# Two fused transformer layers on eight cores: keys and queries in quadrants, pair-wise row maxima, residual in PSUM, another order

## The chip, the cores and the metric

The kernel runs on all 8 cores of one Trainium2 chip. Each core takes 2 of the 16 sequences (128 tokens of 128 features) through both layers; nothing passes between cores. The metric is device time in microseconds (us) of the slowest core, median of the runs.

## The reference

Layer 0 is a post-norm layer with biases, layer 1 a pre-norm RMS layer with masks. All attention has 16 heads of width 8. Cut to what matters:

```python
# layer 0
t2 = mha(x, x, x, sa_w*, sa_b*);        x = layernorm(x + t2, n1_g, n1_b)
t2 = mha(x, ctx, ctx, ca_w*, ca_b*);    x = layernorm(x + t2, n2_g, n2_b)
t2 = moe(x)   # 8 experts 128 -> 512 -> 128, relu, top-2 of softmax(x @ r_w + r_b)
x = layernorm(x + t2, n3_g, n3_b)
# layer 1
xn = rmsnorm(x, norm1_w); h = x + mha(xn, xn, xn, tgt_mask)
hn = rmsnorm(h, norm2_w); h = h + mha(hn, ctx, ctx, src_mask)
hn = rmsnorm(h, norm3_w); out = h + moe_ffn(hn)   # shared expert + 8 experts, silu, top-2
# mha, per head: softmax(mask(q @ k.T / sqrt(8))) @ v, heads joined, @ wo
```

Every attention here uses a scale of HD^-0.5 (HD = 8).

## The kernel before

**Tiles.** A core has two sequences, b = 0 and b = 1, and each has its own SBUF tiles and four PSUM banks of 128x512 floats: SC0, SC1, OB and TB. Four attention stages (st = 0, 1 for layer 0 self and cross, st = 2, 3 for layer 1) and two expert blocks run per sequence. Everything is float32; the score matmuls run on values cut in a high part and a rest (fp32r), so that q_hi x (k_hi + k_lo) plus q_lo x k_hi gives the score.

**One stage of one sequence.** `kproj` projects keys (SC0, 128 rows: the features of half the heads twice) and values (SC1). ACT writes KHM, DVE writes AB = keys minus KHM, so that AB holds the high part in partitions 0 to 63 and the rest in 64 to 127. `ka` (DVE) and `kc` (POOL) make A, four copies of AB, each masked to the heads of one c. `kb` (POOL) copies the lower half of A to KB, whose upper half holds constant ones that pick a shift row. `qproj` fills TB; ACT copies it twice (QH in fp32r, QF in full), DVE makes the two masked copies QA of QH (`qa`), POOL takes the difference QL and two masked copies of it into QB (`ql`). Then four score tiles of 128x512 (`s1`, g = 0..3, query-major), a row maximum of each (`mx`, DVE), the negated maxima NM (`nm`), their transpose (`nt`, PE), its copy into rows of QB, one quadrant by ACT (`sc`) and one by DVE (`sd`). `s2` computes the scores again, key-major and with the shift inside the matmul; ACT takes the exponential (`ex`), PE multiplies with the values (`av`). OT is filled by DVE (`ot0`) and ACT (`ot1`), transposed back in four (`tk`), normalised (`nr`, DVE), transposed (`hb`), copied (`at`), multiplied with wo into OB (`op`). `rs` (DVE) adds the residual X and takes the norm's statistics, `pw` (POOL) raises them to -0.5, `yn` (DVE) scales, `fm` transposes, `ns` (ACT) writes the features XT that the next `qproj` reads. In st = 2, 3 masks are added by bf16 matmuls.

**Experts.** `h` is one hidden block (4 matmuls of 128x128, in SC0 or SC1), `hr` its activation, `hs` (layer 1, DVE) completes silu, `y` is one output block (in TB or OB), `ad` (DVE) adds it to X times its gate. `rank` and `gates` choose the two experts. `j1` and `j2` are the layer norm and the RMS statistics between the layers.

**Order.** The string ORDER (lines 91 to 146) lists all pieces once, as name.b.st (or name.b.layer.expert). Each engine runs through the list and issues only what is its own, so ORDER sets each engine's queue; an engine waits in that order for semaphores and never passes a waiting instruction. `keep_clock` issues bf16 matmuls without use ahead of four points of each stage of layer 0 (L348).

**DMA.** SP issues all loads at the start, in the order of use; the last weights land long before the layer that reads them. Each sequence's output goes out when its last `ad` is done, b = 0 first.

## Time and profile before

| | us |
|---|---|
| median of 3 runs | 161.45 (160.71 to 161.5) |
| profiled execution, its own time | 160.65 |
| its span, first to last instruction, slowest core (core 6) | 158.9 |
| spans of the eight cores | 155.9 to 158.9 |
| busy: PE, PE weight load | 145.9 (92%), 120.0 (76%) |
| busy: DVE, ACT, POOL | 104.5 (66%), 76.4 (48%), 48.6 (31%) |

The 1.75 us between span and time are outside the instructions. A PE that is shown busy is not a PE at its peak: a matmul's shown length holds its latency, and the matmuls without use count too. What PE must do is read better from back-to-back blocks in the chain of waits (an `h` or `y` block is 0.89 us there, two of its lines in the list).

### The profile page before, as it was taken

The page shows a single profiled execution, that of the slowest core. Times are in us where ns is not written, and L with a number is a line of the kernel's source. Part 1 is how long each engine was busy: PE and PEld are TensorE (multiplying, and loading weights), DVE is VectorE, ACT ScalarE, POOL GpSimd, SP SyncE. Part 2 cuts the span into 40 slices and gives each one's busy share as a digit, 9 for nine tenths or more (in the row PEclk, how much of TensorE's full clock was granted, in tenths as well). Part 3 has the DMA queues.
Part 4 walks back from the last instruction along what each step waited for, and adds up shares of the span by engine and source line. Part 5 has one row for each costly group of instructions (what it writes and reads, how often), then busy time and mean ns, then how long its engine had stood idle before and what let it go on. Part 6 is the DMA issues. An engine that isn't in the chain of part 4 may idle for free.

```text
span 158.9 us, 3414 instructions; the slowest of 8 cores (155.9 to 158.9 us)
## 1 busy us (share of the span) xinstructions
PE 145.9 (92%) x1218; PEld 120.0 (76%) x1218; DVE 104.5 (66%) x320; ACT 76.4 (48%) x209; POOL 48.6 (31%) x94
## 2 busy tenths in 40 slices
PE   6997799979999999999999939999689999999993
PEld 1954566646578999999997717696458899999993
DVE  0459785695957542663776798684897764757563
ACT  3644356548355665648537503637408334424330
POOL 4575706839230030110902189201750010000000
PEclk9999999999999999999999995999999999999999
DMA  5999999899950000000000000000000000000001
GB/s 141 166 232 268 248 333 239 288 322 308 319 192 5 0 0 0 4 0 0 4 2 0 0 2 4 0 0 4 0 0 0 6 0 0 0 4 0 0 4 33
DMA packets 7088, 12.42 MB, mean 78 GB/s; under 512 B 920, under 2 KB 2080, under 8 KB 7072
## 3 DMA queue, kind: packets, MB, share of 16 engines
q1 hardware_dynamic: 6784, 12.13, 27.1%
q8 instruction: 10, 0.16, 0.4%
q10 hardware_dynamic: 288, 0.08, 0.2%
q14 instruction: 6, 0.05, 0.1%
HBM read 12.07 MB, written 0.13 MB: 77 GB/s over the span
## 4 chain that ended last, share of the span: by engine, by line
PE 79%; DVE 12%; issue 3%; DMA 2%; ACT 1%
PE SC L530 20%; PE TB L550 10%; PE OB L550 9%; DVE MX L786 6%; PE SC L468 5%; PE SC L470 4%; PE OB L481 3%; PE TB L378 3%; PE SC L409 3%; PE SC L465 3%; PE SC L363 2%; DMA XF<-x_feat 2%; PE TB L493 2%; PE TB L348 2%; PE SC L348 2%
## 5 line engine op out<-in xcount | busy, mean ns | idle before, releaser
L1087 POOL TENSOR_TENSOR RD<-RE,EXPN 128x1 f32<-128x1 f32 x12 | 6.6, 550 | 61.3 <-DVE RE L857 34.9
L666 ACT ACTIVATE PT<-SC 128x512 f32<-128x512 f32 x32 | 18.7, 597 | 12.8 <-PE SC L470 12.3
L702 ACT ACTIVATE HT<-SC,CV 128x128 f32<-128x128 f32 x64 | 18.1, 368 | 10.7 <-PE SC L530 7.2
L468 PE MATMUL SC<-QA,A 128*128 128x256 f32 x64 | 21.1, 354 | 2.2 <-ACT QB L657 1.0
L786 DVE TENSOR_REDUCE MX<-SC 128x4 f32<-128x512 f32 x24 | 16.1, 686 | 4.1 <-PE SC L409 3.7
L530 PE MATMUL SC<-XT,W1b 128*128 128x128 f32 x144 | 18.2, 276 | 0.1
L530 PEld LDWEIGHTS SC<-XT,W1b 128*128 128x128 f32 x144 | 17.1, 192 | 0.5 <-issue 0.5
L707 ACT ACTIVATE HT<-SC 128x512 f32<-128x512 f32 x18 | 10.5, 597 | 14.3 <-PE TB L550 7.2
L971 DVE SCALAR_TENSOR_TENSOR HT<-HT,SC 128x512 f32<-128x512 f32 x18 | 12.2, 684 | 7.7 <-ACT HT L707 7.5
L530 PE MATMUL SC<-XT,W1a 128*128 128x128 f32 x128 | 16.9, 278 | 0.0
L470 PE MATMUL SC<-QB,KB 128*128 128x256 f32 x64 | 16.6, 283 | 0.0
L468 PEld LDWEIGHTS SC<-QA,A 128*128 128x128 f32 x64 | 12.5, 195 | 4.5 <-issue 2.0
L530 PEld LDWEIGHTS SC<-XT,W1a 128*128 128x128 f32 x128 | 15.4, 192 | 0.6 <-issue 0.2
L1048 POOL TENSOR_SCALAR A<-AB,CV 128x256 fp32r<-128x256 f32 x24 | 11.7, 502 | 10.9 <-DVE AB L753 10.0
L470 PEld LDWEIGHTS SC<-QB,KB 128*128 128x128 f32 x64 | 12.4, 193 | 0.5
L409 PE MATMUL SC<-A,QA 128*128 128x512 f32 x24 | 12.1, 539 | 0.7 <-DVE MX L786 0.3
L780 DVE TENSOR_SCALAR QA<-QH,CV 128x256 fp32r<-128x256 f32 x16 | 9.3, 619 | 3.4 <-ACT QH L646 3.0
L550 PE MATMUL TB<-W2b,HT 128*128 128x128 f32 x80 | 10.6, 277 | 0.0
L550 PEld LDWEIGHTS TB<-W2b,HT 128*128 128x128 f32 x80 | 9.6, 192 | 0.2 <-issue 0.2
L683 ACT ACTIVATE XT<-OB,CV 128x128 f32<-128x128 f32 x10 | 4.0, 405 | 11.3 <-PE OB L511 11.2
L657 ACT ACTIVATE QB<-TB 32x128 fp32r<-32x128 f32 x16 | 4.3, 268 | 10.0 <-PE TB L433 9.5
L988 DVE SCALAR_TENSOR_TENSOR X<-OB,G,X 128x128 f32<-128x128 f32 x16 | 5.5, 349 | 5.4 <-PE OB L550 4.8
(149 smaller groups left out, 300.8 us busy)
## 6 DMA issues: line engine op xcount, KB each, us to landing
W1b<-w SPq DMA_DIRECT2D x9, 256.0 KB, 6.9
...
MI<-masks SPq DMA_DIRECT2D x1, 512.0 KB, 10.6
...
```

Of the source, the lines that this page charges most:

```text
L409: pe.matmul(o[:], QA[b][:, a, j, :], A[b][:, a], start=st < 2, stop=True, skip_group_check=True).then_inc(s1[b], 1)
L468: pe.matmul(half, A[b][:, a, 2 * c2 + cc, :], QA[b][:, a], start=st < 2, stop=False, skip_group_check=True)
L470: i = pe.matmul(half, KB[b][:, a, 2 * c2 + cc, :], QB[b][:, a], start=False, stop=True, skip_group_check=True)
L530: i = pe.matmul(SC[x % 2][b][:, c * S:(c + 1) * S], W1[l][:, e, c * 128:(c + 1) * 128], XT[(1, 4)[l]][b][:], start=True, stop=True)
L550: i = pe.matmul(y_bank(b, x), HT[x % 2][b][:, c, :], W2[l][:, e, c, :], start=c == 0, stop=c == HC - 1, skip_group_check=True)
L666: act.activation(PT[b][:, u, :], s2_bank(b, u)[:], ACT.Exp).then_inc(ex[b], 1)
L702: i = act.activation(HT[x % 2][b][:, c, :], SC[x % 2][b][:, c * S:(c + 1) * S], ACT.Relu, bias=B1[:, e, c:c + 1])
L707: act.activation(HT[x % 2][b][:].rearrange("p c t -> p (c t)"), SC[x % 2][b][:], ACT.Tanh, scale=0.5).then_inc(th[b], 1)
L780: i = dve.tensor_scalar(QA[b][:, :, j, :], QH[b][:], col(QM + j), None, ALU.mult)
L786: dve.tensor_reduce(MX[b][:, a, j, :], s1_bank(b, g)[:].rearrange("p (c k) -> p c k", c=CS), AX.X, ALU.max).then_inc(mx[b], 1)
L971: dve.scalar_tensor_tensor(HT[x % 2][b][:].rearrange("p c t -> p (c t)"), HT[x % 2][b][:].rearrange("p c t -> p (c t)"), 1.0, SC[x % 2][b] ...
L1048: i = pool.tensor_scalar(A[b][:, :, c, :], AB[b][:], col(CM + c), 1.0, ALU.mult, ALU.mult)
```

## The change

- **Quadrants of 32.** `twice` duplicates the features by 32, not by 64: partitions 0 to 31 and 64 to 95 hold high parts, 32 to 63 and 96 to 127 the rest. The heads of j = 0 are now in partitions 0 to 63, those of j = 1 in 64 to 127.
- **Query copies without masks.** QA of j is copied by ACT straight from PSUM, 64 partitions only; the other half of the tile is zero from one memset at the start. DVE's `qa` is gone, and so are QH and QL. POOL's `ql` is two subtractions of 32 partitions, straight into QB. 1/sqrt(8) is applied in the exponential.
- **Key copies.** KB = AB x mask + ones is made straight from AB, four pieces of 128x256: by POOL (`kb`), and in st = 0, 2 two of the four by ACT (`kx`). It no longer waits for A.
- **Maxima.** The four banks are one PSUM tile P; `mx` reduces two banks (1024 columns) at once, twice per stage instead of four times.
- **Shift rows.** Both quadrant copies (`sc`, `sd`) are ACT's.
- **Norms.** In st = 0, 1 a matmul of X with the identity puts the residual in OB (`ri`), `op` adds to it, and statistics and scaling read PSUM. The RMS sum takes its epsilon from a 129th column. `j1`/`j2` need one operation less between the two powers.
- **`tk` in two halves**, after `ot0` and `ot1`; the values' copy `va` stands ahead of `ab`; `keep_clock` calls (as many as before in number and size) are pieces of ORDER (`w0` to `w3`); `masks` (the tiles MZ, MA and MF, once) moves from the first expert block into stage 1; the list ORDER is a new one.

```diff
-kproj.0.0 qproj.0.0 kh.0.0 qproj.1.0 kproj.1.0 qh.0.0 ab.0.0 qf.0.0 va.0.0 kc.0.0 qa.0.0 qh.1.0
+kproj.0.0 kproj.1.0 va.0.0 kh.0.0 qproj.0.0 va.1.0 kh.1.0 qproj.1.0 ab.0.0 qh.0.0 w0.0 ka.0.0
...
+        P = [ctx.enter_context(nc.psum_tensor(f"P_{b}", [128, 4 * 512], F32)) for b in range(NB)]
+        OB, SC, TB = banks(0), [banks(1), banks(2)], banks(3)
...
+            def residual_in(b, st):
...
+                pe.matmul(OB[b][:, D:2 * D], ID, X[b][:], start=True, stop=False,
+                          skip_group_check=True)
...
+            def queries_hi(b, st):
+
+                act.wait_ge(qp[b], st + 1)
+                for j in range(JS):
+                    rows = slice(HALF * j, HALF * (j + 1))
+                    if st < 2:
+                        for a in range(2):
+                            n = query_bias(st, a)
+                            i = act.activation(QA[b][rows, a, j, :], TB[b][rows, a * S:(a + 1) * S],
+                                               ACT.Identity, bias=CV[rows, n:n + 1])
+                    else:
+                        i = act.activation(QA[b][rows, :, j, :], TB[b][rows, 0:2 * S]
+                                           .rearrange("p (a t) -> p a t", a=2), ACT.Copy)
+                i.then_inc(qh[b], 1)
...
+            def keys_shift_rows(b, st):
+
+                act.wait_ge(ab[b], st + 1)
+                for c in range(2, CS):
+                    i = act.activation(KB[b][:, :, c, :], AB[b][:], ACT.Identity, scale=col(HM + c),
+                                       bias=col(SM + c))
+                i.then_inc(kx[b], 1)
...
-            def queries_hi(b, st):
-                dve.wait_ge(qh[b], st + 1)
-                for j in range(JS):
-                    i = dve.tensor_scalar(QA[b][:, :, j, :], QH[b][:], col(QM + j), None, ALU.mult)
-                i.then_inc(qa[b], 1)
...
+            def row_max(b, st, a):
+                dve.wait_ge(s1[b], 4 * st + 2 * a + 2)
+                src = P[b][:, 512 * (1 - a):512 * (3 - a)]
+                dve.tensor_reduce(MX[b][:, a, :], src.rearrange("p (h k) -> p h k", h=JS * CS),
                                   AX.X, ALU.max).then_inc(mx[b], 1)
...
-                dve.tensor_tensor(dst[:], OB[b][:, D:2 * D], X[b][:], ALU.add).then_inc(ln[b], 1)
                 if st < 2:
-                    dve.wait_ge(ln[b], k + 1)
-                    moments(b, dst[:], k + 1)
...
+                    moments(b, OB[b][:, D:2 * D], k)
...
+                for c in range(CS if st % 2 else 2):
+                    i = pool.tensor_scalar(KB[b][:, :, c, :], AB[b][:], col(HM + c), col(SM + c),
+                                           ALU.mult, ALU.add)
+                i.then_inc(kb[b], 1)
```

**ACT at the start of the program.** Tiles end in _0 or _1 for the sequence; QB rows are the shift copies, PT the exponentials. Before:

```order
L633 ACTIVATE KHM_0<-SC0_0,CB,CV 128x128 x2
L646 ACTIVATE QH_0<-TB_0,CB 128x128 x2
L646 ACTIVATE QF_0<-TB_0,CB 128x128 x2
L646 ACTIVATE QH_1<-TB_1,CB 128x128 x2
L646 ACTIVATE QF_1<-TB_1,CB 128x128 x2
L633 ACTIVATE KHM_1<-SC0_1,CB,CV 128x128 x2
L657 ACTIVATE QB_0<-TB_0 32x128
```

And with the change:

```order
L631 ACTIVATE KHM_0<-P_0,CV 128x128 x2
L631 ACTIVATE KHM_1<-P_1,CV 128x128 x2
L647 ACTIVATE QA_0<-P_0,CV 64x128 x4
L670 ACTIVATE KB_0<-AB_0,CV 128x2x128 x2
L659 ACTIVATE QF_0<-P_0,CV 128x128 x2
L621 ACTIVATE IDB<-CV 128x128
L670 ACTIVATE KB_1<-AB_1,CV 128x2x128 x2
L647 ACTIVATE QA_1<-P_1,CV 64x128 x4
L659 ACTIVATE QF_1<-P_1,CV 128x128 x2
L677 ACTIVATE QB_0<-P_0 32x128
L687 ACTIVATE QB_0<-P_0 32x128
```

The first shift copy of sequence 0 had 12 activations of keys and queries ahead of it, now 21 instructions.

**POOL between stage 0 and stage 1**, from sequence 1's stage 0 on. Before:

```order
L1060 TENSOR_SCALAR QB_1<-QL_1,CV 64x2x128 x2
L1087 TENSOR_TENSOR RD_0<-RE_0,EXPN 128x1
L1048 TENSOR_SCALAR A_0<-AB_0,CV 128x2x128 x4
L1094 TENSOR_TENSOR YG_0<-YN_0,RV 128x128
L1097 TENSOR_TENSOR X_0<-YG_0,BS 128x128
L1069 TENSOR_SCALAR KB_0<-A_0 64x1024
```

And with the change:

```order
L1068 TENSOR_TENSOR QB_1<-QF_1,QA_1 32x2x128 x2
L1078 TENSOR_SCALAR KB_0<-AB_0,CV 128x2x128 x4
L1096 TENSOR_TENSOR RD_0<-RE_0,EXPN 128x1
L1058 TENSOR_SCALAR A_0<-AB_0,CV 128x2x128 x4
L1058 TENSOR_SCALAR A_1<-AB_1,CV 128x2x128 x4
L1096 TENSOR_TENSOR RD_1<-RE_1,EXPN 128x1
```

Four key copies now stand ahead of sequence 0's power (RD_0), and eight ahead of sequence 1's (RD_1).

**DVE in stage 2 of sequence 1**, with stage 3 of sequence 0 behind it. Before:

```order
L786 TENSOR_REDUCE MX_1<-OB_1 128x4
L810 CAST QB_1<-TB_1 32x128
L786 TENSOR_REDUCE MX_1<-SC0_1 128x4
L780 TENSOR_SCALAR QA_0<-QH_0,CV 128x2x128 x2
L798 TENSOR_SCALAR NM_1<-MX_1,MF 128x2x4
L803 TENSOR_SCALAR CA_1<-NM_1 128x2x4
L810 CAST QB_1<-TB_1 32x128
L786 TENSOR_REDUCE MX_0<-SC0_0 128x4
```

And with the change:

```order
L810 TENSOR_REDUCE MX_1<-P_1 128x8
L823 TENSOR_SCALAR NM_1<-MX_1,MF 128x2x4
L828 TENSOR_SCALAR CA_1<-NM_1 128x2x4
L810 TENSOR_REDUCE MX_0<-P_0 128x8
```

The query masks of sequence 0 and the shift copies no longer stand in DVE's queue around sequence 1's second set of maxima.

## Rows read from the trace of the kernel before

**Rows 1.** The page, groups of instructions: busy us, mean ns | idle before, releaser.
```profile
L1087 POOL TENSOR_TENSOR RD<-RE,EXPN 128x1 f32<-128x1 f32 x12 | 6.6, 550 | 61.3 <-DVE RE L857 34.9
```
**Rows 2.** Windows: start:end, length, busy us (instructions) PE, PEld, DVE, ACT, POOL, clock, DMA.
```profile
10.60:30.20 19.60, 16.95 (x145) 10.94 (x143) 14.45 (x38) 9.37 (x23) 10.24 (x20) 1.00 0.97 271
84.00:100.00 16.00, 13.29 (x100) 9.83 (x99) 12.70 (x40) 7.54 (x19) 9.57 (x16) 0.89 0.01 2
```
**Rows 3.** The chain of waits that ended last: start us, us, what.
```profile
47.33 0.99 PE SC L530 x8
...
82.41 0.89 PE OB L550 x8
...
124.70 1.09 PE TB L550 x8
```
**Rows 4.** Groups by form: line, engine, tiles, shapes xcount, busy us, mean ns.
```profile
L786 DVE TENSOR_REDUCE MX<-SC 128x4 f32<-128x512 f32 x24 | 16.1, 686 | 4.1 <-PE SC L409 3.7
L780 DVE TENSOR_SCALAR QA<-QH,CV 128x256 fp32r<-128x256 f32 x16 | 9.3, 619 | 3.4 <-ACT QH L646 3.0 <-ACT QH L650 0.3
L1056 POOL TENSOR_TENSOR QL<-QF,QH 64x256 f32<-64x256 f32 x8 | 5.9, 735 | 0.8 <-ACT QF L646 0.8
L810 DVE CAST QB<-TB 32x128 fp32r<-32x128 f32 x16 | 4.7, 297 | 2.8 <-PE TB L433 2.4
L657 ACT ACTIVATE QB<-TB 32x128 fp32r<-32x128 f32 x16 | 4.3, 268 | 10.0 <-PE TB L433 9.5
L637 ACT ACTIVATE KHM<-SC,CV 128x256 fp32r<-128x256 f32 x4 | 1.9, 477 | 0.9 <-PE SC L363 0.9
L650 ACT ACTIVATE QH<-TB 128x256 fp32r<-128x256 f32 x4 | 1.6, 390 | 1.6 <-PE TB L378 1.6
```
**Rows 5.** Timeline, stages 0 and 1: start us, us, engine, line, operation [idle before].
```profile
7.82 0.64 ACT L646 ACTIVATE QH<-TB,CB 128x128 fp32r<-128x128 f32 x2
...
13.84 0.35 PE L468 MATMUL SC<-QA,A 128*128 128x256 f32 x1 [0.25 <-DVE QB L810]
...
16.51 1.04 POOL L1069 TENSOR_SCALAR KB<-A 64x1024 fp32r<-64x1024 f32 x1 [0.16 <-POOL A L1048]
16.57 1.87 DVE L780 TENSOR_SCALAR QA<-QH,CV 128x256 fp32r<-128x256 f32 x2
...
18.70 0.70 PE L409 MATMUL SC<-A,QA 128*128 128x512 f32 x2 [0.21 <-DVE QA L780]
...
30.23 0.70 PE L409 MATMUL SC<-A,QA 128*128 128x512 f32 x2 [0.18 <-issue]
...
50.26 0.49 DVE L910 TENSOR_SCALAR MZ<-MI 128x256 f32<-128x256 int32 x2
...
52.44 0.17 DVE L926 TENSOR_TENSOR MF<-MF 128x4 f32<-128x4 f32 x1
```
**Rows 6.** Timeline, junction of the layers, then stages 2 and 3.
```profile
83.75 0.29 DVE L853 BATCH_NORM_STATS2 BN<-X 128x6 f32<-128x128 f32 x1
...
88.02 0.33 PE L511 MATMUL OB<-CV,YN 128*128 128x128 f32 x1 [0.23 <-DVE YN L903]
...
91.35 0.82 DVE L780 TENSOR_SCALAR QA<-QH,CV 128x256 fp32r<-128x256 f32 x2
...
92.73 0.38 PE L408 MATMUL SC<-MA,IDB 128*128 128x512 bf16 x1 [1.35 <-DVE VA L775]
...
95.78 1.84 POOL L1048 TENSOR_SCALAR A<-AB,CV 128x256 fp32r<-128x256 f32 x4
...
97.66 0.63 PE L465 MATMUL SC<-MA,IDB 128*128 128x512 bf16 x1
...
98.33 1.30 DVE L780 TENSOR_SCALAR QA<-QH,CV 128x256 fp32r<-128x256 f32 x2 [0.25 <-ACT QH L650]
...
113.35 1.50 DVE L780 TENSOR_SCALAR QA<-QH,CV 128x256 fp32r<-128x256 f32 x2
...
114.95 0.38 PE L408 MATMUL SC<-MA,IDB 128*128 128x512 bf16 x1 [0.48 <-issue]
```

More of the change, by code:

```diff
@@ L196, in two_layers @@
         BEF = RV[:, R_BEF:].rearrange("p (i j) -> p i j", i=NE)
-        X = each("X", [128, D])
+        XE = each("X", [128, D + 1])
+        X = [t[:, 0:D] for t in XE]
         XT = [each(f"XT{i}", [128, S]) for i in range(5)]
@@ L484, in values, with token_major @@
                 i.then_inc(av[b], 1)
[L486 to L492 removed]
+            def token_major(b, half, st):
+                if half == 0:
+                    pe.wait_ge(ot0[b], st + 1)
+                    if st >= 2:
+                        pe.wait_ge(cw[b], st - 1)
+                else:
+                    pe.wait_ge(ot1[b], st + 1)
+                for u in (2 * half, 2 * half + 1):
                     i = pe.transpose(TB[b][:, u * S:(u + 1) * S], OT[b][:, u, :], ID)
                 i.then_inc(tk[b], 1)
+            def residual_in(b, st):
+                pe.wait_ge(ot0[b], st + 1)
+                if st == 0:
+                    pe.wait_ge(x0, 1)
+                else:
+                    pe.wait_ge(xg[b], 1)
+                pe.matmul(OB[b][:, D:2 * D], ID, X[b][:], start=True, stop=False,
+                          skip_group_check=True)
             def heads_back(b, st):
                 pe.wait_ge(an[b], st + 1)
[L498 removed]
+                pe.matmul(OB[b][:, 0:D], AN[b][:], ID, start=st >= 2, stop=True, is_transpose=True,
+                          skip_group_check=True).then_inc(hb[b], 1)
             def out_proj(b, st):
                 pe.wait_ge(at_[b], st + 1)
[L502 to L503 removed]
+                pe.matmul(OB[b][:, D:2 * D], AT[b][:], WA[st][:, OW_:OW_ + D], start=st >= 2,
+                          stop=True, skip_group_check=True).then_inc(op[b], 1)
             def feature_major(b, i):
[L506 to L509 removed]
                 pe.wait_ge(yn[b], i + 1)
@@ L611, in _ @@
             act.wait_ge(cols_in, 16)
-            act.wait_ge(c_act, 1)
-            for a in range(2):
-                act.activation(CB[:, 4 * a:4 * a + 2], col(key_bias(a, 0), 2), ACT.Copy,
-                               scale=col(LO)).then_inc(c_act, 1)
-                act.activation(CB[:, 4 * a + 2:4 * a + 4], col(query_bias(a, 0), 2), ACT.Copy,
-                               scale=SCALE).then_inc(c_act, 1)
-            act.wait_ge(c_act, 5)
+            act.wait_ge(c_one, 2)
             def mask_identity():
@@ L652, in queries @@
-                i.then_inc(done, 1)
+                    for a in range(2):
+                        i = act.activation(QF[b][:, a, :], TB[b][:, a * S:(a + 1) * S],
+                                           ACT.Identity, bias=col(query_bias(st, a)))
+                else:
+                    i = act.activation(QF[b][:].rearrange("p a t -> p (a t)"), TB[b][:, 0:2 * S],
+                                       ACT.Copy)
+                i.then_inc(qf[b], 1)
+            def keys_shift_rows(b, st):
[4 more added lines that the diff above has]
+                i.then_inc(kx[b], 1)
@@ L1136 @@
     in_r = np.array([h * HD + d for h in R_HEADS for d in range(HD)])
-    twice = lambda v: np.concatenate([v[..., h * HALF:(h + 1) * HALF] for h in (0, 0, 1, 1)], -1)
+    twice = lambda v: np.concatenate([v[..., h * 32:(h + 1) * 32] for h in (0, 0, 1, 1, 2, 2, 3, 3)],
+                                     -1)
+    p = np.arange(128)
     stages = []
```

333 lines of the change are left out of this document (151 added, 182 removed).

## The prediction

> **What bounds the kernel now.** I read the chain of waits first, to see which engine the end hangs on at what time. It falls into five parts. From the first matmul to 47.33 both sequences are in their attention stages 0 and 1. From 47.33 to about 83.3 (the last output block of layer 0, 82.41 plus 0.89) PE goes from expert block to expert block. Then stages 2 and 3 until sequence 1's last values at 124.7, and from there the blocks of layer 1 stand back to back to the end, at 0.89 us each [rows 3]. So the expert parts are PE's own work, the same before and after, and the change can win only in the two attention parts, of 43 and 41.4 us.
>
> What PE waits for there is the second question. The windows show DVE busy for 14.45 of 19.6 us and for 12.70 of 16.0 us, ACT for 9.37 and 7.54 of the same [rows 2]. DVE is the engine that others queue behind. The timeline shows how: before a stage's scores DVE makes two masked query copies, 0.82 us for both when alone, 1.87 when POOL copies keys at the same time [rows 5, 6]; the scores of sequence 1 wait for them at 18.70, and at 114.95 they start just behind the pair of 1.50 [rows 5, 6]. PE itself idles 2.7 of the 16.0 us from 84 on, and its mean granted clock of 0.89 means 3.5 us at the lower of the two levels (1.2 GHz, not 2.4), worth up to 1.8 us of PE's work: together 2.7 to 4.5 us [rows 2]. Over the 41.4 us that makes 7 to 11 by the same rate; the later part is denser, so I take 8 to 9 as the most that can be won there.
>
> **Part by part, by engine.** DVE loses 16 query masks (9.3 us in all) and 16 shift copies (4.7) [rows 4]. Its 32 maxima of 0.686 become 16 over 1024 columns. No row shows the long one. From 128 columns at 0.297 to 512 at 0.686 a column costs 1.0 ns [rows 4], so 1024 are 1.2; the bounds are 1.1 and 1.37 (twice the short one). All 16 are 19.3 against 21.9: 2.6 less. In latency it is nothing: before, the first pair took 1.37 from the end of the first score tile; now 1.2 from the end of the second, some 0.25 later. With some 1.5 of residual and norm steps DVE is 18 us lighter.
>
> ACT gets those shift copies at 0.268 each, 4.3 us [rows 4]. The queries' copies to QA are four of 64x128 in stages 0, 1 (a pair of 128x128 took 0.64, so 1.28 for four instead of 0.64) [rows 5] and two of 0.39 instead of one in stages 2, 3 [rows 4]: +4.1 in all. The eight key copies with ones (`kx`) have no row; the nearest are 0.390 without a pointer and 0.477 with one [rows 4], so 0.39 to 0.6, and I take 0.48, nearest in form: 3.8. ACT is 12 us heavier, 76 to 88.
>
> POOL's key copy KB was one of 1.04 us; four direct ones are 1.84 by the same form's row [rows 5, 6]. In stages 1, 3 this is +0.8 four times; in stages 0, 2 two copies of 0.92, and two subtractions of 0.735 replace 1.7 of query work [rows 4]. POOL is about 2 us heavier, but its queue counts more than its load, below. PE gets four residual matmuls (0.22 each, filling gaps), and the same number of useless ones. The two larger memsets at the start lie ahead of POOL's wait for constants, and cost nothing.
>
> A page of the Trainium skill speaks against moving copies from DVE to ACT: "ScalarE: Activation LUTs", section "Rules for kernel authors", gives simple arithmetic to VectorE. For the shift copy the row says otherwise, 0.268 on ACT against 0.297 on DVE [rows 4]. By that rule the slower rival below would be the likely one.
>
> **Stages 0 and 1: 1.5 us won.** I followed both sequences through the queues of the new order, with the durations above. The start: both key projections now stand ahead of the first query projection, which ends, by my estimate, near 8.1. Then ACT has 8 QA copies and 4 QF at 0.32, 4 key copies at 0.48, the identity and two shift copies, 6.5 us, ahead of the first `s2`: 14.6 against 13.84 before [rows 5], 0.8 later. In return sequence 1's first scores no longer wait until 18.70 [rows 5]; they need POOL's masked keys and ACT's queries, both ready near 14.0: 4.7 earlier. Between stage 0 and 1 POOL has four key copies (1.84) ahead of sequence 0's power of 0.55 [rows 1, 6], and eight ahead of sequence 1's. The statistics come 1.3 us before POOL is free, so the gain that the sequence has from an idle DVE goes there: stage 1's scores at 30.0 against 30.23 [rows 5]. Sequence 1 keeps some 3 of its 4.7. In stage 1 the mask tiles (2.3 us of DVE, from 50.26 to 52.61 [rows 5]) now stand in front of the second shift of sequence 0; before, DVE had that time free under expert blocks. I get the first expert block at 46.9 against 47.33, 0.4 earlier, and what is left then of sequence 1's attention work on PE is 1.1 us, not 2.2. Together 1.5. Bounds: 4 won if POOL's order does not bind, 1 lost if ACT's queue holds up the exponentials as it does at the start.
>
> **Junction: 1.0 won.** From the statistics at 83.75 to the transpose at 88.02 it is 4.27 us [rows 6]. Of five DVE operations between and behind the first power two remain; three go, each about 0.33 from start to start (the nearest row is 0.297 plus a semaphore [rows 4]). For sequence 0 the same is hidden under sequence 1's blocks. Bounds 0.5 and 1.4.
>
> **Stages 2 and 3 of sequence 1: 3.5 won.** (a) Its scores at 92.73 waited for DVE, which did masks of keys and queries and the values in a row; now POOL's own four copies bind, almost as late: 0.4. (b) From these scores to `s2` at 97.66 it is 4.93 [rows 6]. POOL's queue there is now a power, four masked keys of sequence 0 and two subtractions, 0.55 + 1.84 + 1.47 = 3.9, with its starts 4.2: 0.7. (c) At 98.33 sequence 0's query masks, 1.30, stood ahead of sequence 1's second NM in DVE's queue [rows 6]; they are gone: 1.3. (d) At 113.35 the 1.50 of query masks [rows 6] become one further ACT copy of 0.39: 1.1. Sum 3.5. Bounds: 1 (c and d half taken up by ACT, where exponentials of the other sequence stand ahead) and 6 (the 8 to 9 us of PE's waits, less the junction and what no step touches).
>
> Of (d) the Trainium skill, "SBUF — State Buffer", section "Who interferes with whom", says that DVE and GpSimd take turns on a shared port, a whole instruction at a time, and that ACT waits for nobody. The 1.87 against 0.82 fits. By it the copies on ACT keep their 0.39 whatever POOL does; my sum takes the same value.
>
> **End: 0.4 lost.** The last `ad` is now sequence 0's, and SP sends sequence 0's output first, so sequence 1's is issued behind it, one DMA issue after the last addition. Bounds 0 and 1.
>
> **Sum.** 1.5 + 1.0 + 3.5 - 0.4 = 5.6. The profiled execution took 160.65, so 155.05 for it; the median of the runs is 0.8 above that execution, so 155.9.
>
> **Rivals.** (1) *ACT becomes the engine in front.* It gets 12.2 us of copies. Where one stands ahead of an exponential that PE waits for, it costs in full. At the start 0.8 shows so. If over half of the 12.2 land there, the 5.6 are gone; at two thirds, 8.1, the kernel is at 161.45 + 8.1 - 5.6 = 164. For it: both sequences now run in step, so both exponentials and copies come at once. Against: ACT is busy only 48% and 47% of the two windows [rows 2], and some 62% with its share of the 12.2 over the 84 us of both parts. Chance 0.11. (2) *The wait only changes its engine.* POOL's key copies ahead of each power and ahead of `ql` bind wherever DVE did; stages 0 and 1 win nothing, (a), (b) and half of (c), (d) go: 1.0 + 1.2 - 0.4 = 1.8 is left, less 1 us if the mask tiles delay stage 1 in full: 0.8 to 1.8 won, 159.7 to 160.7. Chance 0.13, half of it within the 0.5% that is about what can be told from no change. (3) *The gaps close further.* Two sequences in step fill each other's waits, 4 in the first part and 6 in the later one: 161.45 - 10.6 = 150.9 at most, around 152. Chance 0.12. (4) *The clock.* A gap of PE longer than before, with no useless matmuls in stages 2, 3, puts a stretch at the lower level. It cost up to 1.8 us where it happened [rows 2]; a second one would take back that much, and the present one gone would give it. It changes no sign alone; it is in the width.
>
> **How the numbers follow.** Forecast (153 to 159.5): 0.64. Rivals 0.11, 0.13, 0.12. Faster by over 0.5% (below 160.6) is the forecast, rival 3 and half of rival 2: 0.82; within 0.5%: 0.07; slower: 0.11. The range takes the forecast, most of rival 2 and half of rival 3: 151.8 to 160.9.
>
> **What would show it.** In the profile of the changed kernel: DVE near 86 us busy and ACT near 88; a maximum near 1.2 us; the first `s2` matmul near 14.6 and sequence 1's first scores near 14; POOL's power of sequence 0 behind four key copies at 26; first expert block near 47 with hardly any attention work behind it; last block of layer 0 near 81.8; junction 3.3 us; from there to the last values of sequence 1 some 37 us instead of 41.4. Wrong if ACT is what PE waits for in most rows of the waits, if maxima take over 1.4 us, or if the expert blocks no longer stand back to back.

## The result, and the profile after

| | before | the change |
|---|---|---|
| median of the runs, us | 161.08 (159.31 to 161.5) | 164.41 (163.93 to 164.59) |
| ratio, 95% interval | | 1.0223 (1.0141 to 1.0305) |
| profiled execution: time; slowest span | 160.65; 158.9 | 164.38; 162.6 (core 1) |
| busy DVE, ACT, POOL | 104.5, 76.4, 48.6 | 87.9, 88.9, 51.2 |

The change is 2.2% slower; 3.4% faster was forecast. Ratios here and below leave out executions in which the cores of one half of the chip ran longer at a lower clock, so that a plain median can lie above its ratio.

The page of the changed kernel, busy times and chain of waits:

```profile
PE 148.7 (91%) x1226; PEld 119.8 (74%) x1226; DVE 87.9 (54%) x259; ACT 88.9 (55%) x241; POOL 51.2 (31%) x105
...
PE 78%; DVE 7%; issue 5%; ACT 3%; DMA 3%; POOL 2%; SPq 0%; POOLq 0%
```

The loads came as forecast (86 and 88). So the error is not in how much work went where. The groups by form, of the rows that answer to [rows 4]:

```profile
L810 DVE TENSOR_REDUCE MX<-P 128x8 f32<-128x1024 f32 x16 | 19.5, 1222 | 5.9 <-PE P L409 5.6
...
L1078 POOL TENSOR_SCALAR KB<-AB,CV 128x256 fp32r<-128x256 f32 x24 | 14.1, 594 | 19.0 <-DVE AB L779 13.8 <-DVE AB L783 5.0
...
L1068 POOL TENSOR_TENSOR QB<-QF,QA 32x256 fp32r<-32x256 f32 x16 | 11.5, 721 | 2.1 <-ACT QF L662 1.5
...
L670 ACT ACTIVATE KB<-AB,CV 128x256 fp32r<-128x256 f32 x8 | 4.4, 596 | 0.1
L687 ACT ACTIVATE QB<-P 32x128 fp32r<-32x128 f32 x16 | 4.3, 270 | 0.4
...
L497 PE MATMUL P<-X,CV 128*128 128x128 f32 x8 | 1.6, 287 | 0.0
```

The two windows of [rows 2], on core 1:

```profile
10.60:30.20 19.60, 17.95 (x155) 11.38 (x153) 10.27 (x23) 13.94 (x37) 10.91 (x22) 1.00 0.96 275
84.00:100.00 16.00, 13.65 (x103) 9.82 (x101) 9.84 (x32) 8.54 (x22) 7.60 (x15) 0.89 0.01 2
```

DVE fell from 14.45 to 10.27 and from 12.70 to 9.84 us; PE's idle time in the second fell only from 2.7 to 2.35, at the same clock of 0.89. The chain answers to [rows 3]:

```profile
50.62 0.99 PE P L531 x8
...
84.13 1.01 PE P L551 x8
...
88.30 4.95 issue
93.31 1.26 POOL KB L1078 x2
94.57 0.95 POOL A L1058 x2
...
128.17 1.09 PE P L531 x8
```

The first expert block starts at 50.62 (47.33 before), the last of layer 0 ends near 85.1 (83.3). Behind the junction POOL's key copies are in the chain, where DVE's were.

To compare more than one core, I took the start of each piece on PE in all eight cores of a profiled execution; the table holds the medians of eight (us); for the last block of layer 0 and the last values it is their end. A stretch is worked out as the difference of two rows.

| | before | change | difference of the stretch that ends here |
|---|---|---|---|
| first scores, sequence 0 | 8.85 | 10.05 | +1.2 |
| its first `s2` | 12.25 | 14.22 | +0.8 |
| its scores, stage 1 | 28.56 | 30.72 | +0.2 |
| first expert block | 45.53 | 48.77 | +1.1 |
| end of layer 0's last block | 81.65 | 83.42 | -1.5 |
| `fm.1.2`, sequence 1 behind the junction | 86.37 | 88.26 | +0.1 |
| its scores, stage 2 | 91.18 | 94.05 | +1.0 |
| its `s2`, stage 2 | 96.19 | 99.39 | +0.3 |
| `fm.1.3` | 109.42 | 112.17 | -0.5 |
| its scores, stage 3 | 113.06 | 114.66 | -1.1 |
| its last values | 123.01 | 126.28 | +1.7 |
| end of the span | 157.19 | 160.68 | +0.2 |

The clock explains little of the 3.5 us that these stretches add up to. The mean granted clock of the eight cores was 0.968 to 1.000 before and 0.979 to 1.000 with the change; from 84 to 100 us four cores had 0.89 before and six with the change, the others 1.00.

**Layer 0.** The timeline of core 1, in which [rows 5] has its answers:

```profile
6.24 1.19 PE L370 MATMUL P<-XF,WA 128*128 128x128 f32 x4 [0.83 <-DMA XF<-x_feat]
...
13.96 0.50 PE L409 MATMUL P<-A,QA 128*128 128x512 f32 x1 [1.08 <-DVE MX L810]
...
26.20 2.15 POOL L1078 TENSOR_SCALAR KB<-AB,CV 128x256 fp32r<-128x256 f32 x4 [8.35 <-DVE AB L779]
28.32 0.56 POOL L1096 TENSOR_TENSOR RD<-RE,EXPN 128x1 f32<-128x1 f32 x1
28.92 0.41 DVE L879 TENSOR_SCALAR YN<-P,MV,RD 128x128 f32<-128x128 f32 x1 [2.27 <-POOL RD L1096]
...
29.39 0.33 PE L512 MATMUL P<-CV,YN 128*128 128x128 f32 x1
...
32.46 0.97 PE L409 MATMUL P<-A,QA 128*128 128x512 f32 x3
...
36.19 0.52 DVE L924 TENSOR_SCALAR MZ<-MI 128x256 f32<-128x256 int32 x2
...
38.58 0.16 DVE L819 TENSOR_SCALAR NM<-MX 128x8 fp32r<-128x8 f32 x1
```

PE waits for sequence 1's input at 6.24, ahead of sequence 0's query projection. At 13.96 the fourth score tile waits 1.08 us for a maximum. The power stands behind four key copies of 2.15, the masks ahead of a negated maximum.

**Junction and stages 2, 3** (answers to [rows 6]):

```profile
85.56 0.29 DVE L870 BATCH_NORM_STATS2 BN<-X 128x6 f32<-128x128 f32 x1
...
87.75 0.55 POOL L1096 TENSOR_TENSOR RD<-RE,EXPN 128x1 f32<-128x1 f32 x1 [0.80 <-DVE SQ L865]
...
88.70 0.42 DVE L835 COPY OT<-P 128x256 f32<-128x256 f32 x1 [0.74 <-PE P L473]
...
89.04 0.28 DVE L917 TENSOR_SCALAR YN<-X,RD 128x128 f32<-128x128 f32 x1
...
89.97 0.27 PE L512 MATMUL P<-CV,YN 128*128 128x128 f32 x1
...
93.31 1.26 POOL L1078 TENSOR_SCALAR KB<-AB,CV 128x256 fp32r<-128x256 f32 x2 [5.01 <-DVE AB L783]
...
94.55 0.95 POOL L1058 TENSOR_SCALAR A<-AB,CV 128x256 fp32r<-128x256 f32 x2
...
95.61 0.52 PE L408 MATMUL P<-MA,IDB 128*128 128x512 bf16 x1 [1.24 <-POOL A L1058]
```

The second power is done at 88.30. The scaling YN could start then, but stands behind sequence 0's value copy in DVE's queue, which waits for PE; the transpose stands behind sequence 0's own work on PE. So the junction is 4.41 us, and was 4.27.

### The profile page after: what moved, and what is told of

Same layout as the page of the kernel before. It is cut to its first block, busy times and chain, and to the rows that moved or that the text cites. A ratio compares the mean times of both kernels' runs of the same rounds, so it can differ in the third digit from the quotient of the medians.

```text
span 162.6 us, 3411 instructions; the slowest of 8 cores (159.6 to 162.6 us)
## 1 busy us (share of the span) xinstructions
PE 148.7 (91%) x1226; PEld 119.8 (74%) x1226; DVE 87.9 (54%) x259; ACT 88.9 (55%) x241; POOL 51.2 (31%) x105
## 4 chain that ended last, share of the span: by engine, by line
PE 78%; DVE 7%; issue 5%; ACT 3%; DMA 3%; POOL 2%; SPq 0%; POOLq 0%
PE P L531 19%; PE P L551 19%; PE P L355 5%; PE P L473 5%; PE P L460 4%; DVE MX L810 4%; PE P L409 4%; PE P L462 4%; PE P L385 3%; DMA XF<-x_feat 3%; PE P L408 3%; PE P L487 2%; PE P L457 2%; PE P L370 2%; PE P L433 1%
## 5 line engine op out<-in xcount | busy, mean ns | idle before, releaser
L692 ACT ACTIVATE PT<-P 128x512 f32<-128x512 f32 x32 | 19.1, 597 | 12.0 <-PE P L462 11.7
L729 ACT ACTIVATE HT<-P,CV 128x128 f32<-128x128 f32 x64 | 18.1, 370 | 10.9 <-PE P L551 8.1
L810 DVE TENSOR_REDUCE MX<-P 128x8 f32<-128x1024 f32 x16 | 19.5, 1222 | 5.9 <-PE P L409 5.6
L734 ACT ACTIVATE HT<-P 128x512 f32<-128x512 f32 x18 | 10.8, 597 | 18.8 <-PE P L531 9.9
L460 PE MATMUL P<-QA,A 128*128 128x256 f32 x64 | 20.7, 346 | 0.2 <-issue 0.2
L531 PE MATMUL P<-XT,W1b 128*128 128x128 f32 x144 | 18.8, 277 | 0.0
L409 PE MATMUL P<-A,QA 128*128 128x512 f32 x32 | 16.5, 555 | 2.3 <-DVE MX L810 2.2
L551 PE MATMUL P<-W2b,HT 128*128 128x128 f32 x144 | 18.2, 275 | 0.0
L531 PEld LDWEIGHTS P<-XT,W1b 128*128 128x128 f32 x144 | 17.3, 192 | 0.2 <-issue 0.2
L551 PEld LDWEIGHTS P<-W2b,HT 128*128 128x128 f32 x144 | 17.1, 192 | 0.0
L531 PE MATMUL P<-XT,W1a 128*128 128x128 f32 x128 | 16.9, 276 | 0.0
L551 PE MATMUL P<-W2a,HT 128*128 128x128 f32 x128 | 16.9, 277 | 0.0
## 6 DMA issues: line engine op xcount, KB each, us to landing
WA<-att_w SPq DMA_DIRECT2D x3, 384.0 KB, 10.8
```

The source lines that it names most:

```text
L409: pe.matmul(o[:], QA[b][:, a, j, :], A[b][:, a], start=st < 2, stop=True, skip_group_check=True).then_inc(s1[b], 1)
L460: pe.matmul(half, A[b][:, a, 2 * c2 + cc, :], QA[b][:, a], start=st < 2, stop=False, skip_group_check=True)
L531: i = pe.matmul(SC[x % 2][b][:, c * S:(c + 1) * S], W1[l][:, e, c * 128:(c + 1) * 128], XT[(1, 4)[l]][b][:], start=True, stop=True)
L551: i = pe.matmul(y_bank(b, x), HT[x % 2][b][:, c, :], W2[l][:, e, c, :], start=c == 0, stop=c == HC - 1, skip_group_check=True)
L692: act.activation(PT[b][:, u, :], s2_bank(b, u)[:], ACT.Exp, scale=SCALE).then_inc(ex[b], 1)
L729: i = act.activation(HT[x % 2][b][:, c, :], SC[x % 2][b][:, c * S:(c + 1) * S], ACT.Relu, bias=B1[:, e, c:c + 1])
```

## The experiments

**1 and 2. Edits alone, order alone.** The code of one kernel with the other's list of pieces.

```diff
 # 1: the changed code
-kproj.0.0 kproj.1.0 va.0.0 kh.0.0 qproj.0.0 va.1.0 kh.1.0 qproj.1.0 ab.0.0 qh.0.0 w0.0 ka.0.0
+kproj.0.0 qproj.0.0 kh.0.0 qproj.1.0 kproj.1.0 qh.0.0 ab.0.0 kx.0.0 qf.0.0 va.0.0 kc.0.0 qh.1.0
...
```

> The changed code (quadrant rows, shift copies and copies of queries on ACT, two-bank maxima, ones added in the key copies, residual as a matmul) issued in the order of work of the kernel before; nothing of the computation is left out. Before: 161.1 us, the change: 164.4. Theory ORDER (the edits win what the sum said, about 3 to 5 us, and the new order loses it again by what it queues ahead of the powers, the negated maxima and the first query copies): 156.5 to 159. Theory EDITS (the heavier ACT, 88.9 us against 76.4, and POOL's longer key copies cost on the chain of waits themselves): 163 or more, and VectorE's 17 us less of busy time show nowhere. In between, 160 to 162: the edits are neutral on this path and the whole loss of 3.3 us is the order's.

> The code of the kernel before, issued in the changed kernel's order of work (the query copies with the ones stand right behind their Q0 copy, the clock-holding matmuls where the change has them); nothing of the computation is left out. Theory ORDER: the order alone costs 3 to 6 us, so 164.5 to 167, with the first scores of sequence 1 in the first layer as early as in the change (about 15 us) and the powers of the norms late behind POOL's key copies. Theory EDITS: the order alone is within 1 us of 161.1.

Measured: 169.88 us, ratio 1.0576 (1.0539 to 1.0613), and 178.48, ratio 1.1105 (1.1055 to 1.1154). Experiment 1 lies in the open range of EDITS (163 or more), but 2 should then have stayed within 1 us of 161.1; ORDER misses both. Each half alone is far slower than the pair: the order was made for the edits. Part of both losses is the clock, of which the cores had 0.959 to 0.979 in 1 and 0.942 to 0.971 in 2. "The edits win and the order loses" is wrong, and so is the opposite. What follows is a search for places, within the changed kernel.

**3 and 4. Two suspected places in layer 0.**

```diff
 # 3: the power ahead of the key copies
-... kb.0.1 w1.0.1 av.1.0.3 w3.0.0 ot1.1.0 kproj.1.1 pw.0.0 tk1.1.0 kc.0.1 yn.0.0
+... w1.0.1 av.1.0.3 w3.0.0 ot1.1.0 kproj.1.1 pw.0.0 tk1.1.0 kc.0.1 kb.0.1 yn.0.0
 # 4: the masks behind the first gates
-... kb.1.1 masks.0 s2.0.1.0
+... gates.0.0 masks.0 pw.1.1
```

> The changed kernel with the key copies of POOL that stand ahead of the first power (four KB_0 copies) moved behind it, and the A copies kc.1.1 behind the second stage's first power; nothing is left out. In the change the first power began 1.7 us after its input was there, and the first scores of stage 1 at 32.5 us. Theory POWER (that stall is on the path): the first scores of stage 1 come at 31 or earlier, and the end 1 to 2 us earlier, 162.5 to 163.4. If another queue takes its place (ACT's copies, the DVE maxima, the masks), the end stays within 0.5 us of 164.4.

> The changed kernel with the six causal mask instructions on VectorE moved from stage 1 of sequence 0 (36.2 to 38.7 us, between the last maximum and its negation) back to where they stood before, behind the first gates; nothing is left out. Theory MASKS (NM waited 2.3 us for them, and the exponentials with it): the first expert block starts about 1.5 to 2 us earlier than 50.6, and the end is 1.5 to 2 us earlier, 162.4 to 163. If they then fall into the first expert block's own copies or PE has other work there, the end stays within 0.5 us of 164.4.

Measured: 164.31 us, ratio 1.0222 (1.0174 to 1.0269), and 164.99, ratio 1.0268 (1.0225 to 1.0312). Neither stall was on the path. The timeline of experiment 3 shows what was late next:

```profile
26.44 0.56 POOL L1096 TENSOR_TENSOR RD<-RE,EXPN 128x1 f32<-128x1 f32 x1 [8.95 <-DVE RE L874]
...
27.04 0.41 DVE L879 TENSOR_SCALAR YN<-P,MV,RD 128x128 f32<-128x128 f32 x1 [0.74 <-POOL RD L1096]
...
28.02 0.68 PE L370 MATMUL P<-CF,WA 128*128 128x128 f32 x4
...
28.76 0.38 PE L487 MATMUL P<-CV,OT 128*128 128x128 f32 x2
...
28.98 0.27 PE L512 MATMUL P<-CV,YN 128*128 128x128 f32 x1
```

The power is 1.88 us sooner and the scaling too, but the transpose stands behind sequence 1's key projection and token transposes in PE's queue; it is 0.41 sooner. From the first scores of stage 0 to those of stage 1 it is 20.7 us in the change and 21.1 here (medians of the cores). With the masks moved, NM came at 36.32 on the slowest core, not 38.58, yet from the first scores of stage 1 to sequence 1's `s2` of that stage it is 10.8 us either way: PE had sequence 1's scores in front. In the expert part the masks then stood ahead of sequence 1's scaling YN, and that stretch grew by 0.7 us. So an instruction that stands idle at the head of its queue costs nothing as long as its consumer has other work ahead.

**5 and 7. Single-bank maxima**, in the new order and in the old.

```diff
-            def row_max(b, st, a):
-                dve.wait_ge(s1[b], 4 * st + 2 * a + 2)
-                src = P[b][:, 512 * (1 - a):512 * (3 - a)]
+            def row_max(b, st, g):
+                dve.wait_ge(s1[b], 4 * st + g + 1)
...
                 if g == 3:
-                    pe.wait_ge(mx[b], 2 * st + 1)
+                    pe.wait_ge(mx[b], 4 * st + 1)
```

> The changed kernel with one edit undone: each maximum reads one bank (512 columns) again and signals on its own, so the fourth score tile, which goes into the bank of the first, waits for the first maximum alone and not for the one over two banks. Two single maxima stand where each long one stood; nothing is left out. In the change the weight loads of the scores (the line L409) sat idle 5.4 us before a maximum. Theory LATENCY (the two-bank maximum takes the place of the waits that were removed): 2 to 3 us faster than the change, 161.5 to 162.5, and this wait falls below 2 us. Theory LOAD (VectorE's time is what counts): 0.5 to 1 us slower than the change, since VectorE gets 2.4 us more work.

> The changed code in the order of work before (169.9 us with two-bank maxima), with single-bank maxima at their old four places; nothing is left out. Theory LATENCY: the two-bank maxima cost most of the 9.3 us that the changed code loses in the old order, so 163 to 165. Theory ACT (the copies of queries, keys and shift rows that ACT now does stand ahead of exponentials and the feature copies): still 168 or more. In between they share it.

Measured: 163.26 us, ratio 1.0158 (1.0111 to 1.0205); and 165.72, ratio 1.0276 (1.0221 to 1.0331), against 169.88 with two-bank maxima. What the score matmuls (L409, here L410) waited for, in the change and then with single banks:

```profile
  DVE MX L810: 5.4, 5
```

```profile
  DVE MX L811: 2.4, 5
```

DVE has more to do and the kernel is 1.1 us faster by the ratios, and 4.8 in the old order, where the clock rose too (0.959 to 0.979 on the cores of experiment 1, 0.979 to 1.000 here). The bank of the fourth tile is free after one maximum of 0.68 us behind the first tile, or after 1.22 behind the second. LATENCY has the direction and LOAD has not. In the new order its price is about half of what LATENCY expected, all of it in layer 1, and the wait fell to 2.4 us, not below 2; in the old order 165.72 is just outside its 163 to 165.

**6. The start.** The first query projection ahead of the second key projection, `kc` ahead of `kb`.

```diff
-kproj.0.0 kproj.1.0 va.0.0 kh.0.0 qproj.0.0 va.1.0 kh.1.0 qproj.1.0 ab.0.0 qh.0.0 w0.0 ka.0.0
+kproj.0.0 qproj.0.0 kh.0.0 kproj.1.0 ab.0.0 qh.0.0 va.0.0 w0.0 qproj.1.0 ka.0.0 kc.0.0 kh.1.0
```

> The changed kernel with the start of the order as before the change in kind: the first query projection between the two key projections, sequence 0's masked keys ahead of the value copies, the masked keys (kc) ahead of the key copies with ones (kb) on POOL. Nothing is left out. In the change the first scores come at 10.05 us (median of the cores) against 8.85 before, since the second key projection waits for its input ahead of the first query projection. Theory START (that delay is carried on to stage 1, whose scores are 2.2 us late): first scores at 8.5 to 9, stage 1 scores 1 to 1.5 us earlier, end 1 to 1.5 us earlier, 163 to 163.4. If the delay is swallowed on the way (sequence 1 is early in the change), the end stays within 0.5 us of 164.4.

Measured: 164.1 us, ratio 1.0166 (1.0105 to 1.0227). First scores at 9.14, the end of the median core 160.05 instead of 160.68. In the profiled executions of kernels with the change's start the first scores came between 10.05 and 11.32, as sequence 1's input arrived. Experiment 10 shows such a delay in full at the end (first scores at 11.31, 1.26 later, and 161.95 at the end, 1.27 later). So the start is worth 0.6 us here, and up to 1.3 more where the input comes late; the intervals alone don't separate the two kernels.

**8. The second shift row on VectorE.**

```diff
-                act.activation(QB[b][96:128, a, 1, :], TB[b][96:128, 256 + a * S:256 + (a + 1) * S],
-                               ACT.Copy).then_inc(sd[b], 1)
+                dve.tensor_copy(QB[b][96:128, a, 1, :], TB[b][96:128, 256 + a * S:256 + (a + 1) * S])\
+                    .then_inc(sd[b], 1)
```

> The changed kernel with one edit undone: the 16 copies of the second shift row are VectorE's again (297 ns each in the profile of before) and not ACT's (268 ns each); nothing is left out. Before each key-major score ACT then has one copy in its queue and not two. Theory ACT: 1.5 to 3 us faster than the change, 161.5 to 163, because the two copies no longer stand one behind the other on the path of every second score (8 stages of the two sequences, two each, 0.15 to 0.25 us). Theory LOAD: no change or up to 0.5 us slower, since these copies lay in ACT's free time.

Measured: 169.2 us, ratio 1.053 (1.0484 to 1.0576): 4.8 us slower than the change, which neither theory had. The copies last 0.297 against 0.268, some 0.5 us in all; what costs is the place, in an order that was written for ACT's copies. The timeline at `s2` of sequence 1, stage 2:

```profile
102.31 1.22 DVE L803 TENSOR_REDUCE MX<-P 128x8 f32<-128x1024 f32 x1 [0.95 <-PE P L409]
...
102.66 0.27 ACT L677 ACTIVATE QB<-P 32x128 fp32r<-32x128 f32 x1
103.56 0.30 DVE L827 CAST QB<-P 32x128 fp32r<-32x128 f32 x1
...
104.01 0.38 PE L457 MATMUL P<-MA,IDB 128*128 128x512 bf16 x1 [0.51 <-DVE QB L827]
```

Both copies read one transpose; ACT's starts at 102.66, DVE's 0.9 later, behind a long maximum. Part of the 4.8 us is the clock: from 118 to 128 us five cores had 0.83 here, and all eight 1.00 in the change. The rule of the Trainium skill that gives simple arithmetic to VectorE ("ScalarE: Activation LUTs", "Rules for kernel authors"), which the prediction weighed, would put these copies on DVE; here the measurement decides against it.

**9, 11, 12. Places mended one after the other.** 11 is one place alone:

```diff
-... qproj.1.2 nr.0.2 kproj.0.3 qh.1.2 ab.1.2 hb.0.2 kh.0.3 va.0.3 kb.1.2 ka.1.2 ... kx.1.2 ab.0.3 kc.1.2
+... qproj.1.2 ab.1.2 kc.1.2 nr.0.2 kproj.0.3 qh.1.2 hb.0.2 ka.1.2 kh.0.3 va.0.3 kb.1.2 ... kx.1.2 ab.0.3
```

> The changed kernel with three pieces of sequence 1's stage 2 moved: VectorE splits its keys ahead of sequence 0's normalisation, masks them sooner, and POOL makes the masked keys (kc, 0.95 us) ahead of the key copies with ones (kb, 1.26 us), which only the later scores need. Nothing is left out. In the change the first scores of that stage come at 94.05 us against 91.18 before, with TensorE idle 1.24 us until POOL's masked keys are there. Theory QUEUE: these scores come 1.2 us or more sooner, and the end 1 to 1.5 us sooner, 162.9 to 163.4. If sequence 0's path, which is pushed back by the same moves, ends last: within 0.5 us of 164.4.

> A version made from what the runs so far showed: the changed kernel with single-bank maxima (worth 1.1 us) and its start order mended (worth 0.5), plus three moves in the list of work around stage 2 of sequence 1: the scaling and transpose for sequence 1 at the junction ahead of sequence 0's value copy and token transposes; POOL's masked keys (kc) and VectorE's split keys (ab) of sequence 1 ahead of the key copies with ones and of sequence 0's normalisation; the shift copies of sequence 1 ahead of a query copy of sequence 0 on ACT. Nothing is left out. If the queue places are what is left of the loss: 1.5 to 2.5 us more than the 1.6, so 160.3 to 161.3, level with the kernel before (160.7). If the loss is in the edits' own work, the moves bring under 0.5: 162.3 to 162.8.

> The version made before (single-bank maxima, start and stage 2 mended; level with the kernel before) with moves in layer 0: at the start the clock matmuls of sequence 1 no longer stand ahead of sequence 0's scores, sequence 1's query copy no longer ahead of the first shift copies, POOL's remainders of sequence 0 ahead of sequence 1's key copies; between the stages sequence 0's power, scaling and transpose stand ahead of the key copies of stage 1 and of sequence 1's last projections and token transposes; the six mask instructions stand behind the last negated maxima of stage 1. Nothing is left out. If queue places are what holds layer 0 back: first scores near 8.5 us (was 9.6), stage 1 scores near 28.5 (30.3), masks off the path (1 us), end 1.5 to 3 us earlier than the version before, 158 to 159.5. If the heavier ACT and POOL hold it back: within 0.7 us of that version (its undisturbed executions: about 161).

Measured: 11: 164.01 us, ratio 1.0142 (1.0095 to 1.0189). 9: ratio 1.0019 (0.9956 to 1.0081) from three executions, the plain median of twelve 164.47. 12: 162.01 us, ratio 1.01 (1.0065 to 1.0135). By the median core the end is at 160.92, 159.32 and 158.43, against 160.68 of the change (11 began 0.66 late) and 157.19 before. The scores of 11 come 1.2 us sooner behind layer 0, as QUEUE had it. 9's ratio fits its 160.3 to 161.3, on three executions alone, and 12 missed its 158 to 159.5. In 11 POOL masks the keys first, at 92.98:

```profile
92.98 1.07 POOL L1058 TENSOR_SCALAR A<-AB,CV 128x256 fp32r<-128x256 f32 x2 [4.25 <-DVE AB L783]
...
94.04 1.22 POOL L1078 TENSOR_SCALAR KB<-AB,CV 128x256 fp32r<-128x256 f32 x2
...
94.93 0.38 PE L408 MATMUL P<-MA,IDB 128*128 128x512 bf16 x1
```

From the end of layer 0 to the end of the span it is 77.3 us in the change, 76.3 in 11, 76.2 in 5, 75.7 in 9, and 75.5 before: two mended places and single banks bring layer 1 back to level, no further. In layer 0, version 12 gains 1.2 over 9 at the start and has lost it by the scores of stage 1 (30.23 against 30.29). The timeline of 12 between the stages:

```profile
24.71 0.27 PE L513 MATMUL P<-CV,YN 128*128 128x128 f32 x1
...
26.64 0.38 PE L488 MATMUL P<-CV,OT 128*128 128x128 f32 x2
...
27.70 0.33 PE L503 MATMUL P<-CV,AN 128*128 128x128 f32 x1 [0.68 <-DVE AN L861]
27.86 0.62 PE L386 MATMUL P<-XT,WA 128*128 128x128 f32 x4
```

Sequence 0's transpose is at 24.71, but its query projection (L386) still waits in PE's queue until 27.86 behind sequence 1's head transpose.

**10. The residual on VectorE again.**

```diff
-                    moments(b, OB[b][:, D:2 * D], k)
+                    dve.tensor_tensor(RR[b][:], OB[b][:, D:2 * D], X[b][:], ALU.add)\
+                        .then_inc(ln[b], 1)
+                    dve.wait_ge(ln[b], k + 1)
+                    moments(b, RR[b][:], k + 1)
```

> The changed kernel with one edit undone: in stages 0 and 1 VectorE adds the residual again in SBUF and takes the statistics from there, and the four residual matmuls are gone. Nothing is left out. In the change these matmuls take 1.18 us of TensorE's time in all, not the nothing that I gave them. Theory FILL (they fill gaps; VectorE's addition of about 0.35 us stands on the path twice per sequence): 0.5 to 1.2 us slower than the change, 164.9 to 165.6. Theory QUEUE (TensorE's time is what counts): 0.5 to 1 us faster, 163.4 to 163.9.

Measured: 164.53 us, ratio 1.0229 (1.0169 to 1.029). From the first scores to the end it is 150.6 us in both. The residual in PSUM is worth nothing measurable either way.

**13, 14, 15. Work taken out, work put back.**

```diff
 # 13: no kx.0.2, kx.1.2     # 14: no kb.0.2, kb.1.2, kb.0.3, kb.1.3
 # 15
+            def spare_masks(b, st):
+                dve.wait_ge(qh[b], st + 1)
+                for j in range(JS):
+                    dve.tensor_scalar(QZ[b][:, 1 + 2 * st + j], QZ[b][:, 0], col(HM + j), None, ALU.mult)
```

> The changed kernel without ACT's key copies with ones in stage 2 (four instructions, 2.2 us of ACT's time in all): that part of the computation is left out, KB keeps its values of stage 1. Theory ACT (rival 1: ACT is the engine in front in the later attention part): the time from the last block of layer 0 to the last values falls by 1 to 2 us, 162.4 to 163.4 in all. Theory PLACE (the copies lie beside other work): under 0.4 us, 164.0 to 164.4.

> The changed kernel without POOL's key copies with ones in stages 2 and 3 (twelve instructions, some 7 us of POOL's time): that part of the computation is left out. Theory POOL (rival 2: POOL's key copies bind where VectorE did): 2 to 4 us faster, 160.4 to 162.4, and the first scores of sequence 1's stage 2 come 1.2 us sooner. If the moved pieces of stage 2 already showed all that POOL costs there (1.0 us): 163.2 to 163.6.

> The changed kernel with VectorE's 16 query masks put back as work without use: behind each first query copy, in VectorE's queue, two instructions of 128x256 into tiles that nothing reads, but nobody waits for their result. Nothing is left out. It asks what the 9.3 us taken off VectorE are worth in the changed kernel. Theory RELIEF (VectorE was the engine that others queued behind, and its relief is in the 164.4 and only hidden by other losses): 2 to 5 us slower, 166.4 to 169.4. Theory NO RELIEF (other queues have taken its place, so that VectorE has room): within 0.8 us of 164.4.

Measured: 164.51 us, ratio 1.0278 (1.0215 to 1.0342); 163.8, ratio 1.0195 (1.0142 to 1.0247); 173.07, ratio 1.076 (1.0699 to 1.082). From the end of layer 0 to the end of the span 13 takes 77.1 us and 14 takes 76.0, the change 77.3. So ACT's four key copies of stage 2 cost next to nothing, and 7 us of POOL's copies 1.3 (0.6 by the medians), of which 11 had shown 1.0 to be a matter of place. That speaks against both engines' key copies as a load; ACT's longer query copies were never taken out. The group of 15:

```profile
L811 DVE TENSOR_SCALAR QZ<-QZ,CV 128x256 f32<-128x256 f32 x16 | 6.2, 428 | 8.5 <-ACT QA L651 5.9 <-ACT QA L648 2.5
```

6.2 us of work cost 8.7 us of time, though nobody waits for its result: DVE stood still for 8.5 us ahead of it, held by the wait on ACT's query copies. Some of the 8.7 lies in the start, which was 1.3 later, and some in the clock (0.960 to 0.990 on its cores). VectorE's relief is real. The run put work and wait back together, so it does not say how much belongs to each.

**16 and 17. The version furthest mended.** 16 moves, in the version of 12, sequence 0's query projection right behind its transpose (`fm.0.0 ns.0.0 qproj.0.1`), and clock matmuls of sequence 1 behind sequence 0's scores; 17 also signals the query copies by halves.

```diff
+                if g == 1:
+                    pe.wait_ge(qh[b], 2 * st + 2)
...
-                i.then_inc(qh[b], 1)
+                    i.then_inc(qh[b], 1)
```

> The version with more moves (first transpose at 25.0 us, 2.2 sooner than in the version before it, but the scores of stage 1 still at 30.2) with three further moves between stages 0 and 1: sequence 0's query projection right behind its transpose, ahead of sequence 1's key projection, token transposes and head transpose in TensorE's queue; its query copies sooner on ACT; and the clock matmuls of sequence 1 behind the scores of sequence 0. Nothing is left out. If places in TensorE's queue took the 2.2 us: scores of stage 1 at 27.5 to 28.7, first expert block 1 us sooner, end 0.5 to 1.5 us sooner than 162.0. If sequence 1, pushed back by the same moves, ends last: within 0.4 us of 162.0.

> The same with one edit more: ACT's first query copies signal after each half (64 partitions), so that the first score tile waits for one half (0.39 us in layer 1, 0.62 in layer 0) and only the second for both. Nothing is left out. In the change the scores of stage 3 of sequence 1 waited 0.69 us at 116.53 for these copies. If the copies' latency is on the path there, at the start and in stages 1 and 2: 0.3 to 0.6 us each time, 1 to 2 us in all. If other inputs (POOL's masked keys) are as late: under 0.4 us in all.

Measured: 161.81 us, ratio 1.0069 (1.0034 to 1.0104), and 161.95, ratio 1.0066 (1.0027 to 1.0104). Scores of stage 1 at 29.82 and 29.23 in the median core, the end at 159.11 and 158.10. Halves bring 1.0 us in that view and nothing that the times show. 16 missed its 27.5 to 28.7 for these scores. Its query projection is as early as in the kernel before (26.46 against 26.44 in the median core), but the scores follow 3.36 us later and not 2.12. The timeline of 16, on core 5, says why:

```profile
26.78 1.83 POOL L1060 TENSOR_SCALAR A<-AB,CV 128x256 fp32r<-128x256 f32 x4
...
29.43 1.25 ACT L648 ACTIVATE QA<-P,CV 64x128 fp32r<-64x128 f32 x4 [0.59 <-PE P L386]
...
30.96 0.33 PE L503 MATMUL P<-CV,AN 128*128 128x128 f32 x1 [0.68 <-DVE AN L861]
...
31.83 0.49 PE L508 MATMUL P<-WA,AT 128*128 128x128 f32 x2 [0.55 <-ACT AT L704]
...
32.08 0.94 PE L410 MATMUL P<-A,QA 128*128 128x512 f32 x3
```

The masked keys are there at 28.61 and the query copies at 30.68, yet the scores start at 32.08: sequence 1's head transpose and output projection stand ahead of them in PE's queue and wait for DVE and ACT. The wait has moved to the next place in the same queue, some 1.4 us; no run tried the scores ahead of these two.

By the ratios 16 and 17 take back 2.5 us of 3.6 and are still 0.7% slower than the kernel before. No version is shown to beat it; the interval of 9, from its three executions, spans both sides.

## Why the prediction was wrong

Forecast were 1.5 us won in stages 0 and 1, 1.0 at the junction, 3.5 in stages 2 and 3, and 0.4 lost at the end. In the median core 1.8, 0.1 and 1.4 us were lost instead, and 0.2 at the end. The step that failed is the walk from relieved engines to PE: each removed wait was counted as won in full.

- **Loads (right).** DVE 86, ACT 88 forecast, 87.9 and 88.9 measured; the maximum 1.2 forecast, 1.222 measured. POOL's four key copies were 2.15 to 2.2 and not 1.84; ACT's 0.596 and not 0.48, at the upper bound.
- **"In latency it is nothing" (the maxima; failed).** I compared the end of the pair and not the point at which the first bank comes free for the fourth tile. That wait was in neither the sum nor a rival; it costs 1.1 us in this order, 4.8 in the old one (experiments 5, 7).
- **Stages 0 and 1: 1.5 won (failed: 1.8 lost).** First `s2` at 14.6 forecast, 0.8 late, and 15.46 on core 1. In the median core it is 2.0 late: 1.2 since the second key projection waits for its input, and 0.8 between the first scores and `s2`, which no run took apart (4.17 us, 4.20 with single banks, 3.40 before). Sequence 1's scores at 14.82 came near the 14.0. But stage 1's scores were at 32.46 and not 30.0: sequence 0 was to make up 1.0 us on the way, and lost 0.2 more. I had POOL in front there; with the power moved ahead (experiment 3) PE's own queue was: a transpose of sequence 0 behind four pieces of sequence 1. Experiments 12 and 16 cleared two places of that queue, and the next one held. My hand walk kept the order of DVE, ACT and POOL, but took PE as free whenever an input came. The masks cost nothing where I had feared them (experiment 4). The first expert block, forecast at 46.9, came at 50.62; of its 3.2 us in the median core 1.5 came back up to the last block.
- **Junction: 1.0 won (failed: 0.1 lost).** The three DVE steps did go. YN then stood behind a value copy in DVE's queue, and the transpose behind sequence 0's work. I cut operations from a stretch without asking what stands ahead of its last one.
- **Stages 2 and 3.** (a) 0.4 forecast, 1.0 lost: `kb` ahead of `kc` on POOL, in plain sight of the list, 1.26 us (experiments 11 and 14). (b) 0.7 forecast, 0.3 lost. (c) 1.3 forecast, some 0.5 won. (d) 1.1 forecast and 1.1 won, the one step whose size was right, and 1.7 lost behind it, between these scores and the last values. Of the 1.7 single banks explain 0.5; the rest was not taken apart. In that stretch sequence 0's first expert block of layer 1, which had filled gaps from 116.22 on, now starts at 121.15.
- **Rivals.** The time of rival 1 (164) came true by luck, as far as the runs reach: experiment 13 shows ACT's key copies of stage 2 off the path, and in 8 the second shift copies are 4.8 us better on ACT in this order. What ACT's longer query copies cost is not shown. Rival 3 did not come: PE's idle time in the later window is 2.35 us and was 2.7. Rival 4, the clock, is a small part at most. Rival 2 named the mechanism, a wait that changes its engine, but put it on POOL alone and its price below the gains; PE's queue was the one left out.

What stays open: some 0.9 us of the median core between experiment 17 and the kernel before, all in layer 0, for which the two pieces ahead of stage 1's scores in experiment 16 are the untested candidate; and 1.2 of the 1.7 us ahead of the last values.
